# Score maxima of the cross-attention: one 128-row matmul for two heads in place of two 64-row matmuls

## The diff under test

The two matmuls of a tile of 128 queries become one: the weights are `q_hi` with all 128 rows, both heads of the pair, and what moves is `k_max` with 256 columns, block-diagonal: the keys stand in rows 0 to 63 for the first 128 columns and in rows 64 to 127 for the other 128, with zeros elsewhere. A tile's 256 results lie in one bank, so the view of VectorE's reduction changes; its size doesn't. `keys_values` fills the blocks in two halves of 64 partitions and sets the zeros under the block that served as work space; GpSimd sets the other zeros once. The vector `ones` moves into unused space of `inv`.

```diff
-        ones = mem.sbuf("att_ones", [1, P])
-        k_max = mem.sbuf("k_max", [P, P], F32R)
+        k_max = mem.sbuf("k_max", [P, 2, P], F32R)
+        ones = inv[0:1, 1, 256:256 + P]
         max_bank = lambda b, i: SC if b == 0 and i % 2 else MX
+        max_of = lambda b, i, t: max_bank(b, i)[:, t // 2, t % 2 * 2 * P:(t % 2 + 1) * 2 * P]
...
                     for t in range(TT):
                         rows = slice(t * P, (t + 1) * P)
-                        for odd in range(2):
-                            half = halves[odd]
-                            last = nc.tensor.matmul(max_bank(b, i)[:, odd, rows], q_hi[half, i, rows], k_max[half, :], start=True, stop=True)
+                        last = nc.tensor.matmul(max_of(b, i, t), q_hi[:, i, rows], k_max[:, :, :].rearrange("p o k -> p (o k)"), start=True, stop=True)
                     last.then_inc(max_scores, 1)
...
+                nc.gpsimd.memset(plain(k_max[halves[0], 1, :]), 0.0).then_inc(consts, 1)
...
-                    nc.vector.tensor_tensor(k_max[:, :], plain(k_hi[par][:, :]), live[:, :], ALU.mult)
+                    nc.vector.tensor_tensor(k_max[:, 0, :], plain(k_hi[par][:, :]), live[:, :], ALU.mult)
...
-                    nc.vector.tensor_reduce(k_sum[:, :], plain(k_max[:, :]), AX.X, ALU.add)
+                    nc.vector.tensor_reduce(k_sum[:, :], plain(k_max[:, 0, :]), AX.X, ALU.add)
...
-                    nc.vector.scalar_tensor_tensor(k_max[:, :], dead[:, :], k_sum[:, 0:1], plain(k_max[:, :]), ALU.mult, ALU.add).then_inc(keys_ready, 1)
+                    for half, odd in zip(halves, range(2)):
+                        nc.vector.scalar_tensor_tensor(k_max[half, odd, :], dead[half, :], k_sum[half, 0:1], plain(k_max[half, 0, :]), ALU.mult, ALU.add)
+                    nc.vector.drain()
+                    nc.vector.memset(plain(k_max[halves[1], 0, :]), 0.0).then_inc(keys_ready, 1)
                     nc.vector.drain()
...
-                    tops = m_rows[:, :, i:i + DH + 1:DH].rearrange("p t o -> p o t")
-                    nc.vector.tensor_reduce(tops, max_bank(b, i)[:, :, :].rearrange("p o (t k) -> p o t k", t=TT), AX.X, ALU.max).then_inc(max_taken, 1)
+                    tops = m_rows[:, :, i:i + DH + 1:DH]
+                    nc.vector.tensor_reduce(tops, max_bank(b, i)[:, :, :].rearrange("p h (u o k) -> p (h u) o k", u=2, o=2), AX.X, ALU.max).then_inc(max_taken, 1)
```

More of the change, by code:

```diff
@@ L668, in _ @@
                 pe.wait_ge(firsts_ready, 1)
-                nc.tensor.matmul(OB[:, 1, 0:B * TT], ones[:, :], flat(is_first), start=True, stop=True).then_inc(firsts_spread, 1)
+                nc.tensor.matmul(OB[:, 1, 0:B * TT], ones, flat(is_first), start=True, stop=True).then_inc(firsts_spread, 1)
                 for i in range(3):
@@ L986, in add_rows @@
                                                        ALU.mult, ALU.add).then_inc(x_added, 1)
-                nc.vector.memset(ones[:, :], 1.0)
+                nc.vector.memset(ones, 1.0)
                 def split_wq(k):
@@ L1058, in _ @@
                 variances(range(1, ROWS))
-                dve.wait_ge(consts, 6)
+                dve.wait_ge(consts, 7)
                 low_queries(0, 3)
```

## What the kernel has to compute

```python
# B, S, D = 8, 512, 512; 16 heads of 64; one k and one v head for all of them
xn = layer_norm(x, gamma);  ctx = layer_norm(context, ctx_gamma)
q = (xn @ Wq).reshape(b, n, heads, dim_head).transpose(0, 2, 1, 3) * scale
kv = ctx @ Wkv
k, v = (kv[..., :dim_head], kv[..., dim_head:])
sim = jnp.einsum('bhid,bjd->bhij', q, k)
sim = jnp.where((mask == 0)[:, None, None, :], -jnp.inf, sim)
attn = jax.nn.softmax(sim, axis=-1)
out = jnp.einsum('bhij,bjd->bhid', attn, v)      # then @ Wout, + feed-forward
x = x + jnp.tanh(g_xattn[0]) * out
```

## The kernel as it stood

| | |
|---|---|
| time, median of 3 | 2393.14 us (2392.7 to 2393.7) |
| span of the profiled execution | 2397.8 us |
| TensorE busy | 2126.1 us (89%) |
| VectorE busy | 1331.8 us (56%) |
| ScalarE busy | 672.7 us (28%) |
| GpSimd busy | 621.2 us (26%) |

### One profiled run, no edit

The page is one execution under the profiler, slowest core; times in us unless marked ns, Lnnn a source line. Parts: engine busy times, 40 slices in busy tenths (PEclk is TensorE's granted clock), DMA queues, the critical chain, the costliest instruction groups (busy, mean ns, idle before and its releaser), DMA issues. The chain is left out here.

```text
span 2397.8 us, 30018 instructions
## 1 busy us (share of the span) xinstructions
PE 2126.1 (89%) x11425; PEld 1596.2 (67%) x11425; DVE 1331.8 (56%) x2112; ACT 672.7 (28%) x1066; POOL 621.2 (26%) x552
## 2 busy tenths in 40 slices
PE   6999999999989999999999999999998443644898
PEld 5677777777668778888888888887873111211577
DVE  7665666566437777666776676666651000000387
ACT  2544554455533331111111111112430000000231
POOL 5444654464458850320032000000320000000010
PEclk9899999999999999999999999998998766877899
DMA  4223223311387659664966494434879999999767
GB/s 156 77 103 124 74 78 111 129 62 62 106 313 289 240 207 385 228 219 158 360 228 219 158 369 158 158 128 157 321 283 421 427 427 428 430 426 429 285 231 261
DMA packets 182380, 565.13 MB, mean 236 GB/s; under 512 B 15304, under 2 KB 98792, under 8 KB 152392
## 3 DMA queue, kind: packets, MB, share of 16 engines
q1 hardware_dynamic: 172936, 504.37, 55.9%
q10 hardware_dynamic: 9312, 58.99, 5.9%
HBM read 450.07 MB, written 113.25 MB: 235 GB/s over the span
## 5 line engine op out<-in xcount | busy, mean ns | idle before, releaser
L1444 PE MATMUL ff_down<-w,u 128*128 128x512 f32 x1536 | 362.3, 394 | 8.1 <-DVE ff_x L1717 8.1
L1384 PE MATMUL ff_up<-ff_t,w 128*128 128x512 f32 x1488 | 358.9, 390 | 4.1 <-ACT ff_gate L1517 4.1
L1444 PEld LDWEIGHTS ff_down<-w,u 128*128 128x128 f32 x1536 | 290.7, 190 | 73.4 <-DVE ff_x L1717 12.9
L1384 PEld LDWEIGHTS ff_up<-ff_t,w 128*128 128x128 f32 x1488 | 280.0, 188 | 62.6 <-issue 4.5
L1717 DVE SCALAR_TENSOR_TENSOR ff_x<-ff_down,gates,ff_x 128x512 f32<-128x512 f32 x256 | 191.0, 749 | 86.8 <-PE ff_down L1444 85.1
L2500 PE MATMUL e_down<-e_w,e_ug 128*32 128x512 f32 x480 | 72.7, 760 | 185.9 <-issue 103.5
L1384 PE MATMUL ff_up<-ff_b,w 128*128 128x512 f32 x954 | 234.3, 389 | 0.0
L1384 PEld LDWEIGHTS ff_up<-ff_b,w 128*128 128x128 f32 x954 | 179.3, 188 | 37.3
L2500 PEld LDWEIGHTS e_down<-e_w,e_ug 128*32 128x32 f32 x480 | 18.2, 136 | 239.7 <-issue 151.9
L1509 ACT ACTIVATE ff_gate<-ff_gate 128x512 f32<-128x512 f32 x62 | 39.2, 633 | 410.3 <-DVE ff_gate L1693 410.3
L2608 DVE TENSOR_TENSOR e_u_rows<-e_turned,e_b1T 128x128 f32<-128x128 f32 x16 | 4.7, 292 | 264.5 <-PE e_turned L2491 264.5
(11 more groups left out here) (449 smaller groups left out, 4308.8 us busy)
## 6 DMA issues: line engine op xcount, KB each, us to landing
w<-ff_w_factors SPq DMA_DIRECT2D x48, 1792.0 KB, 7.4
e_wg<-in_L_ffn_e_Wg SPq DMA_DIRECT2D x15, 4096.0 KB, 29.7
e_w<-in_L_ffn_e_W SPq DMA_DIRECT2D x14, 4096.0 KB, 24.2
e_w<-in_L_ffn_e_W ACTq DMA_DIRECT2D x13, 4096.0 KB, 49.8
ff_w_factors<-w SPq DMA_DIRECT2D x15, 1792.0 KB, 7.2
w<-ff_w_parts SPq DMA_DIRECT2D x48, 512.0 KB, 5.0
ff_t<-ff_t_factors SPq DMA_DIRECT2D x16, 1024.0 KB, 14.6
e_w<-in_L_ffn_e_W SPq DMA_DIRECT2D x16, 1024.0 KB, 9.9
```

The lines of the kernel that those rows point to most:

```text
L1384: last = nc.tensor.matmul(bank[:, :], a, m, start=start and c == 0, stop=stop and c == 5)
L1444: last = nc.tensor.matmul(DN[m % 2][:, :], a, w, start=c == 0, stop=c == 5)
```

## A guess before measuring

TensorE was taken to bound the cross-attention; 0.22 to 0.32 us over 56 head pairs gives 12 to 18 us, batch 0 at most 1, some given back; taken as 14 us, so 2379 us, between 2373 and 2387.

## On the chip

New time over old: 0.9937, so faster.

| | before | after |
|---|---|---|
| time, median | 2395.05 us (2392.7 to 2399.8, 6 runs) | 2382.07 us (2375.3 to 2384.6, 6 runs) |
| ratio | | 0.9937, 95% interval 0.9925 to 0.9949 |
| span of the profiled execution | 2397.8 us | 2381.6 us |
| TensorE busy | 2126.1 us | 2107.6 us |

The change makes the kernel faster by 13 us between the medians, 15 us by the ratio (12 to 18 us by its interval).

The account below looks back on a forecast made before the run.

Parts of the forecast that it names:

- TensorE sets the pace: Cross-attention: TensorE busy 69.11 of 70 us at full clock, so time saved between its matmuls should show in the end.
- just fits: Low probabilities end 0.49 us before their matmul starts, so a saving of 0.3 us per head pair still fits.
- The term per pair: Last query matmul to value matmuls, per head pair: 0.92 becomes 0.70 us, 0.22 saved, perhaps 0.32; 12 to 18 us.
- 0.10 on the way out: First value matmul behind the maxima lasts 0.50 instead of 0.40 us; this 0.10 may be saved too.
- The price of one change: Around the maxima, each TensorE change between 128 and 64 rows seems to cost 0.10 us.
- Batch 0: First batch of the cross-attention, half bound by VectorE: adds at most 1 us to the saving.
- What was given back: Cross-attention: a few pairs with more VectorE work will give back some of the saving; no separate size given.
- The rival, a load of 128 weight columns not hidden behind 256 moving columns: Maxima matmuls take 0.23 us each, the stretch 1.15 instead of 0.92, giving 2406 us; slower had chance 0.05.
- VectorE's extra work once a batch: Split multiply-add, drain and memset per batch, estimated at 0.6 us, lie long before their reader.

## Afterwards

### Why the prediction was right

**The main cause.** The change saves TensorE two of four changes between 128-row and 64-row matmuls for each pair of heads, some 0.20 us each: the same four matmuls on 64 rows took 0.40 us more from the last query matmul to the second value matmul (1.33 against 0.93 us). The time fell from 2395.05 to 2382.07 us (ratio 0.9937, interval 0.9925 to 0.9949); 2379 with a range of 2373 to 2387 was forecast. With those four matmuls on 64 rows the kernel took 2398.38 us (before, beside it: 2396.13), so the gain hangs on the rows and not on having half as many matmuls. With the old eight 64-row matmuls left as they were, but moved beside other 64-row work, it took 2384.24 us, most of the gain with the number of matmuls unchanged. The Trainium skill's page "TensorEngine Tiling (Array Packing)" says under "Key Properties" that changing the tiling mode, and not just the tile, drains TensorE; the traces fit this, with 0.33 us instead of 0.23 to the matmul behind such a change and another 0.10 us behind that.

**TensorE sets the pace: right for the kernel before, and no longer after.** Pairs of batches 1 to 6 with maxima took 6.29 to 6.33 us and their matmuls followed each other without a wait. After the change they take 5.99 us, and leaving out half of the remaining maxima (0.23 us of TensorE's work a pair) leaves them at 5.99. The loop from the values over ScalarE's logarithms and exponentials to VectorE's low parts of the probabilities and back to the values has the same length, so the change gained just about what this loop had left. The forecast read 0.49 us between the low parts and their matmul and held that a saving of 0.3 us "just fits". That was right, and it fits with nothing over: of the 0.16 us left, 0.05 is the step from VectorE to TensorE, and some 0.09 is what the two matmuls took longer where they had to wait (0.66 instead of 0.57 us to the next scores).

This length could have been read from the kernel before. In its last batch no queries and maxima follow, only output products in place of the queries, and its pairs took 5.98 to 6.00 us, with TensorE waiting for the low parts:

```profile
613.95 0.49 PE L619 MATMUL att_scores<-q_hi,k_hi 64*128 64x512 f32 x2
...
618.00 1.23 DVE L971 TENSOR_TENSOR prob_lo<-prob,prob_hi 128x1024 fp32r<-128x1024 f32 x1 [0.62 <-ACT prob L760]
...
619.28 0.74 PE L636 MATMUL att_out<-prob_lo,v_hi 128*128 128x512 f32 x2 [0.21 <-DVE prob_lo L971]
619.95 0.50 PE L619 MATMUL att_scores<-q_hi,k_hi 64*128 64x512 f32 x2
```

**The term per pair: at its upper end.** 0.22 us was taken as sure and 0.10 on the way out as possible. TensorE saved both: 0.92 us fell to 0.70, as computed, and the first value matmul from 0.50 to 0.39 us. That is 0.32 to 0.33 us a pair, or 18 us over 56 pairs, the top of the forecast sum of 12 to 18. The price of one change was read too low, 0.10 us where two cost 0.40; the sum came out all the same, since the rest sat in the 0.59 us of the eight old matmuls, which the forecast replaced by 0.47. Batch 0, given at most 1 us, can't be judged: the profiles stand 3.3 us apart where batch 1 begins, with the clock differing there. So 14 us came out as a full term less a larger give-back, in part by balance.

**What was given back: right in kind.** The forecast said that a few pairs with more VectorE work would give some back. In batches 1 to 6 of the profiles the gain is 12.6 us, where 48 pairs' maxima at 0.32 us would give 15.4. One part shows in the fourth pair of batches 1 to 5, where a pair takes 6.24 us instead of 5.99. The timeline there:

```profile
323.77 0.61 POOL L879 CAST oT_hi<-acc 128x512 fp32r<-128x512 f32 x1 [1.34 <-DVE acc L981]
323.99 1.48 DVE L974 TENSOR_TENSOR prob_lo<-prob,prob_hi 128x1024 fp32r<-128x1024 f32 x1 [0.28 <-ACT prob L759]
325.51 0.74 PE L635 MATMUL att_out<-prob_lo,v_hi 128*128 128x512 f32 x2
```

In this pair's time VectorE also works on the masks of a later batch, so its normalised outputs and with them GpSimd's cast come later. The cast now lies across VectorE's low parts, which take 1.48 us instead of 1.23, and TensorE waits. No run took the cast away, but the kernel after has other overlaps, and the time grows with them one for one: where a GpSimd operation runs on for 0.06, 0.25, 0.34, 0.40 and 0.72 us into the low parts, they take 1.23, 1.33, 1.42, 1.48 and 1.80 us. GpSimd pays likewise when it comes second: its subtraction `oT_lo` takes 1.29 us alone and 2.16 where the low parts still have 1.02 us to go. The Trainium skill's page "SBUF — State Buffer" says under "SBUF: two separate sides" that a VectorE operation with two SBUF inputs and a GpSimd operation that reads SBUF exclude each other from a shared pair of ports; the trace agrees, with each delay some 0.15 us shorter than its overlap. The slow pair of batch 6 (6.28 us) is another case: ScalarE takes up an exponential 0.36 us late there, and why is not shown. The rest of the give-back lies in the changes from one batch to the next and was not taken apart. GpSimd's other work shifts against the low parts there, to either side: in the last pair of batches 1 to 4 they took 1.71 to 2.08 us before the change and 1.23 after, in that of batch 6 1.45 before and 1.80 after. So part of what the profiles differ by at these places is such a shift, and no direct saving of TensorE's.

**The rival, a load of 128 weight columns not hidden behind 256 moving columns: did not happen.** The forecast's way to a slower kernel had each of the four take 0.23 us; they follow each other every 0.12 us. It was near, though: cut into eight of 128 columns they need 0.105 us each, for half the columns, and the kernel takes 2405.1 us, slower than before the change.

**VectorE's extra work once a batch lies off the path: right.** The split multiply-add (0.71 us instead of 0.35), the drain and the memset (0.17 us) come some 7 us before the next batch's scores, and the maxima that read `k_max` follow later still. Together they took 1.01 us (294.22 to 295.23) where the one multiply-add before took 0.35, so 0.66 us more, near the 0.6 estimated.

### What to carry to other kernels

Group TensorE's matmuls by their number of rows: a short run of 64-row matmuls between 128-row ones paid for two changes, 0.40 us around 0.5 us of work. Moving it beside other 64-row work gained about as much (ratio 0.9955, interval 0.9937 to 0.9973) as filling the other rows with zeros (0.9937, 0.9925 to 0.9949). Joining two 64-row matmuls pays only with enough moving columns: here 256 took 0.12 us, and 128 still 0.105. And before the next cut in the same loop, ask which chain has the loop's length now, and look for a stretch of the old trace where the engine to be relieved has less to do: here a further 0.23 us less on TensorE gained nothing per pair, and the last batch had shown it.

### What was not expected of the hardware

The last four and the last two of the eight 64-row matmuls in the kernel before (its TensorE timeline from two later moments on):

```profile
326.76 0.39 PE L598 MATMUL att_maxima<-k_max,q_hi 64*128 64x128 f32 x4
```

```profile
326.88 0.28 PE L598 MATMUL att_maxima<-k_max,q_hi 64*128 64x128 f32 x2
```

Two 64-row matmuls of 128 columns, one on each half of the rows, run side by side, a pair of them every 0.11 to 0.12 us (326.76 to 326.88), so within the run the eight small ones were no slower than the four large ones, one every 0.12 us; the loss was at their ends. And a matmul that waits for its data can cost more than the wait: the two last value matmuls took 0.66 us to the next scores where TensorE had waited for the low parts, and 0.57 where it had not. The same was seen between VectorE and GpSimd: an operation that meets another one on the way was held up for nearly the whole overlap, 1.80 us instead of 1.23 with 0.72 us of it.
